# Query steps of graph attention: rings of eight for marks and edge rows, source statistics moved into them, source moments in parts of 15 and 18 units

## The chip, the cores and the metric

The kernel runs on one core of one Trainium2 chip. A core has five engines that run their own instruction streams and meet only at semaphores: TensorE (PE, matmuls and transposes), VectorE (DVE, elementwise work, statistics, scans), ScalarE (ACT, activations), GpSimd (POOL, here the indirect DMAs) and SyncE (SP, here the plain DMAs). The metric is the device time of one execution in microseconds; less is better. Three executions were timed before the change.

## The reference, cut to what matters

A graph has 50,000 nodes with 96 features and 12,500 edges that are sorted by destination. A gated layer of three rounds comes first, and then the layer that the change is in, attention over the edges:

```python
x = x + gated_layer(relu(layernorm(x)), edges)       # three rounds
h = relu(layernorm(x))
Q, K, V = (h @ W + b).reshape(N, 8, 12)              # for Wq, Wk, Wv
E = (edge_attr @ We + be).reshape(-1, 8, 12)
score = K[src] * Q[dst] / sqrt(12) * E
score = exp(clip(score.sum(-1, keepdims=True), -5, 5))
wV = segment_sum(V[src] * score, dst)
Z = segment_sum(score, dst)
x = x + (wV / (Z + 1e-6)).reshape(N, 96)
```

Only nodes that are the destination of some edge change in this last layer.

## The kernel before

The edges are padded to 12,672 and cut into 33 units (`EDGE_UNITS`) of 384 edges, three tiles (`J`) of 128. The attention is the last phase of the program, from about 1312 us of its 1607 on. When it begins, the rows of the destinations stand in `dst_h`, the rows of the sources are still being gathered from `out` into `src_h` by POOL (99 indirect DMAs, one a tile, three of them issued before the phase), and the projected edge features lie in memory as `e_rows`, one block of 128 rows by 288 values a unit.

**Query steps.** They run over the units from the last to the first (`BACK_ORDER`), n = 0 to 32. `destination_stats` (DVE) takes mean and variance sums of each tile with one batch-norm instruction; after unit 8 and after unit 33 of that order a group of 18 small DVE instructions and one that multiplies by `run_ends` turns sums into scale and shift. `norm_destinations` (ACT) writes the normalised rows `hd`, zero except where a run of edges with one destination ends. `turn_destinations` (PE) transposes three tiles. `scan_back` (DVE) is one scan over 384 columns from right to left, `hd_t = mark * earlier + row`, which spreads a destination's row over its run; the marks are `goes_back`, one row broadcast over 96 partitions by a DMA of SP. `project_query` (PE) multiplies by Wq, `query` (ACT) copies to `q_all`, and `query_with_edges` (DVE), two steps behind the scan, multiplies by the edge rows `e`, which SP loads too. `goes_back` and `e` have four buffers each (`NORM_RING`); SP loads the two of step n + 4 when `query_made` has counted step n, which on DVE comes after the scan of step n + 2. On DVE one step reads: scan n, destination statistics while there are any, query n - 2.

**Between the steps.** DVE takes the statistics of 25 source units (`source_stats`, 75 instructions), then their moments (`source_moments(0)`). Only then can ACT normalise the sources (`norm_sources`), and PE transpose and project them to keys and values (`turn_sources`, `project`).

**Source steps.** u = 0 to 32. Each makes on DVE: `carry(u-1)` (a scan forward over the transposed messages, with marks `goes_on`), `messages(u)`, `key_by_query(u+1)`, `scores(u+1)`, `mix_up(u-1)` (three instructions; the last adds into `dst_h` and raises `mixed`), and at its end the statistics of two more source units while there are any; at u = 6 `source_moments(1)` for units 25 to 32. POOL scatters the three tiles of a unit to `out` when `mixed` has counted it, after it has waited until every gather of sources has landed.

DVE, ACT and POOL work strictly in the order of their code. SP sends its loads in this order: the four pairs, eight rows of `goes_on`, then one pair after each `query_made`, then one row of `goes_on` after each `carried`.

Of the kernel before, what the change touches and what calls it, by code (L numbers as in the profile page):

```python
# [25 lines left out]
C = 96  # L26
# [3 lines left out]
P = 128  # L30
J = 3
U = P * J
# [3 lines left out]
EDGE_UNITS = -(-N_EDGES // U)  # L36
# [17 lines left out]
ALU = mybir.AluOpType  # L54
# [43 lines left out]
def build(nc, x, src_col, dst_col, dst_next_col, dst_tile, dst_tile_before, src_tab, rank_tab,  # L98
# [24 lines left out]
    with ExitStack() as ctx:  # L123
        def sb(name, shape, dt=F32, stack=ctx):
            return stack.enter_context(nc.sbuf_tensor(name, shape, dt))
# [1039 lines left out]
        with phase() as st:  # L1165
# [5 lines left out]

            NORM_RING = 4
            NORM_AHEAD = NORM_RING - 1

            src_stats, src_moment = sb("att_src_stats", [P, E_TILES, 6], stack=st), sb("att_src_moment", [P, 5, E_TILES], stack=st)
            dst_stats, dst_moment = sb("att_dst_stats", [P, E_TILES, 6], stack=st), sb("att_dst_moment", [P, 5, E_TILES], stack=st)
            goes_on = ring("goes_on", [M_COLS, U])
            e = [sb(f"att_e{k}", [P, J * C], stack=st) for k in range(NORM_RING)]
            goes_back = [sb(f"att_goes_back{k}", [C, U + 1], stack=st) for k in range(NORM_RING)]
            q_all = sb("att_q_all", [P, E_TILES, C], stack=st)  # L1180
# [22 lines left out]
            in_loaded = [sem(f"att_in_loaded{k}", st) for k in range(RING)]  # L1203
            back_loaded = [sem(f"att_back_loaded{k}", st) for k in range(NORM_RING)]
            e_in = [sem(f"att_e_in{k}", st) for k in range(NORM_RING)]
            BACK_ORDER = list(range(EDGE_UNITS - 1, -1, -1))
            BACK_STARTS, BACK_ENDS = (0, 8), (8, EDGE_UNITS)
            SRC_STARTS, SRC_ENDS = (0, 25), (25, EDGE_UNITS)
            BACK_STEPS, SRC_STEPS = MOMENT_STEPS + 13, MOMENT_STEPS + 12
# [8 lines left out]
            @block.sync  # L1218
            def _(sp):
                def load(i, k):  # L1220
                    if exists(i, k, EDGE_UNITS):
                        sp.dma_start(goes_on[k][:], goes_on_row[0:1, bass.ds((RING * i + k) * U, U)].partition_broadcast(M_COLS)
                                     ).then_inc(in_loaded[k], 16)

                def load_back(n):
                    if n < EDGE_UNITS:
                        v = BACK_ORDER[n]
                        cols = min(U + 1, E_PAD - v * U)
                        sp.dma_start(goes_back[n % NORM_RING][:, 0:cols], goes_on_row[0:1, v * U:v * U + cols].partition_broadcast(C)
                                     ).then_inc(back_loaded[n % NORM_RING], 16)  # L1230
                        sp.dma_start(e[n % NORM_RING][:], e_rows[v * P:(v + 1) * P, :]).then_inc(e_in[n % NORM_RING], 16)

                for n in range(NORM_RING):
                    load_back(n)
                for k in range(RING):
                    load(0, k)
                for n in range(EDGE_UNITS):
                    sp.wait_ge(query_made, n + 1)
                    load_back(n + NORM_RING)

                for u in range(EDGE_UNITS):
                    sp.wait_ge(carried, u + 1)
                    load(u // RING + 1, u % RING)
# [156 lines left out]
            def _(dve):  # L1400
# [82 lines left out]
                def scan_back(n):  # L1483

                    v = BACK_ORDER[n]
                    dve.wait_ge(d_turned, n + 1)
                    dve.wait_ge(back_loaded[n % NORM_RING], 16 * (n // NORM_RING + 1))
                    wait(dve, q_projected, n - 1)
                    wait(dve, scanned_back, n)
                    later = no_later[:] if n == 0 else hd_t[1 - n % 2][0:C, 0:1]  # L1490
                    nc.vector.tensor_tensor_scan(hd_t[n % 2][0:C, ::-1], goes_back[n % NORM_RING][:, U:0:-1], (turn, sums)[n % 2][0:C, U - 1::-1], later,  # L1491
                                                 op0=ALU.mult, op1=ALU.add).then_inc(scanned_back, 1)

                def query_with_edges(n):
                    mine = q_all[:, BACK_ORDER[n] * J:(BACK_ORDER[n] + 1) * J, :]
                    dve.wait_ge(q_copied, n + 1)
                    dve.wait_ge(e_in[n % NORM_RING], 16 * (n // NORM_RING + 1))
                    nc.vector.tensor_tensor(mine, e[n % NORM_RING][:].rearrange("p (j c) -> p j c", j=J), mine, ALU.mult).then_inc(query_made, 1)  # L1498

                for n in range(BACK_ENDS[0]):  # L1500
                    destination_stats(n)
                for n in range(EDGE_UNITS):
                    scan_back(n)
                    for later in range(BACK_ENDS[0] + 4 * n, min(BACK_ENDS[0] + 4 * n + 4, EDGE_UNITS)):
                        destination_stats(later)
                    if n >= 2:
                        query_with_edges(n - 2)
                for n in range(EDGE_UNITS - 2, EDGE_UNITS):
                    query_with_edges(n)
                for u in range(SRC_ENDS[0]):  # L1510
                    source_stats(u)
                source_moments(0)
# [4 lines left out]
                for u in range(EDGE_UNITS):  # L1517
# [8 lines left out]
                    for later in range(SRC_ENDS[0] + 2 * u, min(SRC_ENDS[0] + 2 * u + 2, EDGE_UNITS)):  # L1526
                        source_stats(later)
                    if u == 6:
                        source_moments(1)
# [68 lines left out]
```

## Time and profile before

| | us |
|---|---|
| three executions timed | 1605.19, 1610.95, 1612.19 |
| their median | 1610.95 |
| the profiled execution, its own time | 1608.73 |
| its span, first to last instruction | 1607.00 |
| query steps, first scan to last query product | 1325.6 to 1413.3 |
| statistics and moments of 25 source units | 1413.3 to 1429.9 |
| first messages of the source steps | 1443.3 |
| last scatter ends on POOL | 1595.7 |

The times of the rows are microseconds from the span's start. A timeline lists instructions in order of time, several of one kind merged into one row; what an engine waited for stands in brackets behind the instruction that came after the wait. SPq rows are the moments when SP handed a DMA to its queue. TensorE's clock is granted in two levels, shown as 0.5 (1.2 GHz) and 1.0 (2.4 GHz). A mean over a stretch can lie between.

### The profile page before, as it was taken

The page shows a single profiled execution, that of the slowest core. Times are in us where ns is not written, and L with a number is a line of the kernel's source. Part 1 is how long each engine was busy: PE and PEld are TensorE (multiplying, and loading weights), DVE is VectorE, ACT ScalarE, POOL GpSimd, SP SyncE. Part 2 cuts the span into 40 slices and gives each one's busy share as a digit, 9 for nine tenths or more (in the row PEclk, how much of TensorE's full clock was granted, in tenths as well). Part 3 has the DMA queues.
Part 4 walks back from the last instruction along what each step waited for, and adds up shares of the span by engine and source line. Part 5 has one row for each costly group of instructions (what it writes and reads, how often), then busy time and mean ns, then how long its engine had stood idle before and what let it go on. Part 6 is the DMA issues. An engine that isn't in the chain of part 4 may idle for free. (4 is left out here: it accounts for less than half of the span.)

```text
span 1607.0 us, 26446 instructions
## 1 busy us (share of the span) xinstructions
PE 1392.3 (87%) x6450; PEld 1042.3 (65%) x6450; DVE 1338.3 (83%) x3198; ACT 920.9 (57%) x1996; POOL 738.1 (46%) x735
## 2 busy tenths in 40 slices
PE   3988699999899999999999999999999917936673
PEld 2544577776677777777777777777677715725552
DVE  4878699999878899999977899988878858558884
ACT  1222699999888677777633476666633314623441
POOL 6776277774100067720000068787610037755675
PEclk9966799999999999999999999999999965557875
DMA  6997499999722266654533499999973234611220
GB/s 186 308 304 225 143 250 256 256 258 241 170 67 82 94 188 203 202 181 167 181 119 122 155 290 327 324 326 325 310 200 111 75 109 115 166 41 45 66 64 24
DMA packets 158760, 292.34 MB, mean 182 GB/s; under 512 B 26635, under 2 KB 51463, under 8 KB 158669
## 3 DMA queue, kind: packets, MB, share of 16 engines
q1 hardware_dynamic: 111187, 214.16, 40.0%
q0 software_dynamic: 38016, 66.89, 21.1%
q10 hardware_dynamic: 9466, 10.27, 2.2%
q8 instruction: 35, 0.57, 0.2%
q14 instruction: 56, 0.46, 0.1%
HBM read 171.18 MB, written 121.02 MB: 182 GB/s over the span
## 5 line engine op out<-in xcount | busy, mean ns | idle before, releaser
L875 PE MATMUL gates<-w_h,h_t 97*128 97x288 f32 x2952 | 841.7, 410 | 7.4 <-DVE n L1039 6.1
L875 PEld LDWEIGHTS gates<-w_h,h_t 97*128 97x128 f32 x2952 | 522.9, 190 | 125.7 <-DVE n L1039 16.9
L941 ACT ACTIVATE rz<-gates 128x576 f32<-128x576 f32 x492 | 317.0, 644 | 290.4 <-PE gates L879 176.3
L184 POOL DMA_INDIRECT src_h<-h_table,src_row x198 | 217.6, 1099 | 402.2 <-issue 401.9
L1039 DVE TENSOR_TENSOR n<-gates,rz 128x288 f32<-128x288 f32 x492 | 221.5, 450 | 112.6 <-ACT rz L941 89.4
L889 ACT ACTIVATE h_t<-turn 96x384 f32<-96x384 f32 x492 | 234.5, 477 | 9.9 <-PE turn L844 9.7
L896 ACT ACTIVATE n<-n 128x576 f32<-128x576 f32 (+1 forms) x249 | 167.9, 674 | 49.4 <-DVE n L1054 46.1
L879 PE MATMUL gates<-w_f,agg_t 97*128 97x288 f32 x594 | 193.6, 408 | 0.0
L844 PE MATMUL turn<-ident,rows_a 128*96 128x128 f32 x1083 | 178.8, 273 | 15.0 <-issue 13.4
L1074 DVE TENSOR_TENSOR diff<-rz,diff 128x576 f32<-128x576 f32 (+1 forms) x249 | 183.7, 738 | 0.0
L844 PEld LDWEIGHTS turn<-ident,rows_a 128*96 128x96 f32 x1083 | 126.4, 126 | 87.1 <-issue 38.2
L684 POOL DMA_INDIRECT src_h<-out,src_row x99 | 95.2, 961 | 145.7 <-issue 139.4
L1054 DVE TENSOR_TENSOR n<-aside,n 128x576 f32<-128x576 f32 x189 | 141.1, 747 | 0.0
L879 PEld LDWEIGHTS gates<-w_f,agg_t 97*128 97x128 f32 x594 | 113.4, 191 | 32.0
L1067 DVE TENSOR_TENSOR diff<-rows_a,n 128x576 f32<-128x576 f32 (+1 forms) x166 | 123.1, 742 | 6.4 <-DMA out<-diff 6.3
L184 POOL DMA_INDIRECT dst_h<-in_x,dst_safe x99 | 105.8, 1069 | 46.0 <-issue 26.6
L1253 POOL DMA_INDIRECT out<-dst_h,scatter_idx x99 | 97.3, 982 | 64.2 <-issue 38.7
L813 POOL DMA_DIRECT2D h_table<-diff x66 | 64.2, 973 | 112.1 <-DVE diff L1074 77.6
L193 POOL DMA_INDIRECT src_h<-in_x,src_idx x99 | 93.7, 946 | 34.9 <-issue 29.6
L1030 DVE TENSOR_TENSOR_SCAN agg_t<-run_marks,agg_t,aside 96x384 f32<-96x384 f32 x96 | 96.3, 1003 | 0.0
L487 DVE BATCH_NORM_STATS2 x_stats<-x_rows 128x6 f32<-128x96 f32 x393 | 71.3, 245 | 23.4 <-DMA x_rows<-in_x 23.1
L910 ACT ACTIVATE rows_b<-rows_a,x_moment 128x96 f32<-128x96 f32 x197 | 83.0, 456 | 12.9 <-DMA rows_a<-in_x 12.9
(170 smaller groups left out, 1683.1 us busy)
## 6 DMA issues: line engine op xcount, KB each, us to landing
h_table<-n SPq DMA_DIRECT2D x162, 288.0 KB, 2.9
rows_a<-h_table SPq DMA_DIRECT2D x162, 288.0 KB
x_rows<-in_x SPq DMA_DIRECT2D x65, 288.0 KB
rows_a<-in_x SPq DMA_DIRECT2D x65, 288.0 KB
h_table<-diff POOLq DMA_DIRECT2D x65, 288.0 KB, 6.1
rows_b<-in_x SPq DMA_DIRECT2D x65, 288.0 KB
out<-n SPq DMA_DIRECT2D x65, 288.0 KB, 7.5
out<-diff POOLq DMA_DIRECT2D x65, 288.0 KB, 7.3
```

The source lines that it names most:

```text
L184: nc.gpsimd.indirect_dma_start(dest[:, t], None, table, bass.IndirectOffsetOnAxis(ap=idx[:, t:t + 1], axis=0)).then_inc(done, 16)
L844: last = nc.tensor.transpose(turn[0:C, P * j:P * (j + 1)], state_of(s)[:, s.slot(k), j, :], ident[:])
L875: last = nc.tensor.matmul(gates[par][:, j, 0:G3], h_t[par][:, P * j:P * (j + 1)], w_h[:], start=True, stop=True)
L879: last = nc.tensor.matmul(gates[par][:, j, C:C + G3], agg_t[k % 2][:, P * j:P * (j + 1)], s.weight[:], start=False, stop=True, skip_group_ ...
L889: nc.scalar.activation(h_t[(s.first + k) % 2][0:C, :], turn[0:C, 0:U], ACTF.Relu if s.norm else ACTF.Copy).then_inc(h_t_ready, 1)
L896: nc.scalar.activation(pair_of(n, s, k, w), pair_of(n, s, k, w), ACTF.Tanh).then_inc(n_ready, w)
L941: nc.scalar.activation(rz[:, s.slot(k)], gates[(s.first + k) % 2][:, :, C:G3], ACTF.Sigmoid).then_inc(rz_ready, 1)
L1039: nc.vector.tensor_tensor(n[:, slot], gates[(s.first + k) % 2][:, :, 0:C], rz[:, slot, :, 0:C], ALU.mult).then_inc(mul_done, 1)
L1054: nc.vector.tensor_tensor(pre, aside[:, 0:G3].unsqueeze(1).to_broadcast([P, w, G3]), pre, ALU.add).then_inc(pre_ready, w)
L1067: nc.vector.tensor_tensor(out_, h_, n_, ALU.subtract).then_inc(diff_done, w)
L1074: nc.vector.tensor_tensor(d, rz[:, slot:slot + w, :, C:2 * C], d, ALU.mult).then_inc(zdiff_done, w)
L1253: nc.gpsimd.indirect_dma_start(out, bass.IndirectOffsetOnAxis(ap=scatter_idx[:, t:t + 1], axis=0), dst_h[:, t], None, bounds_check=N_NODES ...
```

## The change

Five things change, all in the attention phase. `BACK_RING` gives `goes_back` and `e` eight buffers each. SP loads eight pairs first; after that it sends the marks of step n + 8 when the scan of step n is done, and the edge rows of step n + 6 when the query product of step n - 2 is done. The first eight rows of `goes_on` go out behind all of these instead of ahead of most. Fifteen source units (45 statistics instructions) move into the query steps, one unit in each even step from 4 to 32. The parts of the moments become 15 and 18 units, so the source steps 0 to 8 carry two units of statistics each, where steps 0 to 3 did, and the second moments come at step 8 instead of 6.

```diff
-            NORM_RING = 4
+            NORM_RING, BACK_RING = 4, 8
...
-            e = [sb(f"att_e{k}", [P, J * C], stack=st) for k in range(NORM_RING)]
-            goes_back = [sb(f"att_goes_back{k}", [C, U + 1], stack=st) for k in range(NORM_RING)]
+            e = [sb(f"att_e{k}", [P, J * C], stack=st) for k in range(BACK_RING)]
+            goes_back = [sb(f"att_goes_back{k}", [C, U + 1], stack=st) for k in range(BACK_RING)]
...
-            SRC_STARTS, SRC_ENDS = (0, 25), (25, EDGE_UNITS)
+            SRC_STARTS, SRC_ENDS = (0, 15), (15, EDGE_UNITS)
...
-                for n in range(NORM_RING):
+                def load_edges(n):
+                    if n < EDGE_UNITS:
+                        v, slot = BACK_ORDER[n], n % BACK_RING
+                        sp.dma_start(e[slot][:], e_rows[v * P:(v + 1) * P, :]).then_inc(e_in[slot], 16)
+
+                for n in range(BACK_RING):
                     load_back(n)
+                    load_edges(n)
+                for n in range(EDGE_UNITS):
+                    sp.wait_ge(scanned_back, n + 1)
+                    load_back(n + BACK_RING)
+                    if n >= 2:
+                        sp.wait_ge(query_made, n - 1)
+                        load_edges(n - 2 + BACK_RING)
                 for k in range(RING):
                     load(0, k)
-                for n in range(EDGE_UNITS):
-                    sp.wait_ge(query_made, n + 1)
-                    load_back(n + NORM_RING)
...
                     if n >= 2:
                         query_with_edges(n - 2)
+                    if n >= 4 and n % 2 == 0:
+                        source_stats((n - 4) // 2)
                 for n in range(EDGE_UNITS - 2, EDGE_UNITS):
                     query_with_edges(n)
-                for u in range(SRC_ENDS[0]):
-                    source_stats(u)
                 source_moments(0)
...
-                    if u == 6:
+                    if u == 8:
                         source_moments(1)
```

SP's queue at the head of the query steps; the number in a name is the buffer. Before:

```order
L1229 DMA att_goes_back3<-goes_on 96x385
L1231 DMA att_e3<-e_rows 128x288
L1222 DMA att_goes_on0<-goes_on 104x384
...
L1222 DMA att_goes_on7<-goes_on 104x384
L1229 DMA att_goes_back0<-goes_on 96x385
L1231 DMA att_e0<-e_rows 128x288
```

The same place now:

```order
L1229 DMA att_goes_back3<-goes_on 96x385
L1235 DMA att_e3<-e_rows 128x288
L1229 DMA att_goes_back4<-goes_on 96x385
...
L1235 DMA att_e7<-e_rows 128x288
L1229 DMA att_goes_back0<-goes_on 96x385
L1229 DMA att_goes_back1<-goes_on 96x385
L1229 DMA att_goes_back2<-goes_on 96x385
L1235 DMA att_e0<-e_rows 128x288
```

Four more pairs stand where the rows of `goes_on` stood, and from the second round on the marks run two loads ahead of the edge rows.

DVE at the end of the query steps, from the scan of step 31 (`att_hd_t1`) to the first instruction of the source moments. Before:

```order
L1491 SCALAR_TENSOR_TENSOR att_hd_t1<-att_goes_back3,att_hd_t0,att_sums 96x384
L1498 TENSOR_TENSOR att_q_all<-att_e1,att_q_all 128x288
L1491 SCALAR_TENSOR_TENSOR att_hd_t0<-att_goes_back0,att_hd_t1,att_turn 96x384
L1498 TENSOR_TENSOR att_q_all<-att_e2,att_q_all 128x288
L1498 TENSOR_TENSOR att_q_all<-att_e3,att_q_all 128x288
L1498 TENSOR_TENSOR att_q_all<-att_e0,att_q_all 128x288
L1413 BN_STATS att_src_stats<-src_h 128x6 x75
L314 TENSOR_TENSOR att_src_moment<-att_src_stats 128x75
```

The same place now, with the statistics of step 30 ahead of it:

```order
L1421 BN_STATS att_src_stats<-src_h 128x6 x3
L1499 SCALAR_TENSOR_TENSOR att_hd_t1<-att_goes_back7,att_hd_t0,att_sums 96x384
L1506 TENSOR_TENSOR att_q_all<-att_e5,att_q_all 128x288
L1499 SCALAR_TENSOR_TENSOR att_hd_t0<-att_goes_back0,att_hd_t1,att_turn 96x384
L1506 TENSOR_TENSOR att_q_all<-att_e6,att_q_all 128x288
L1421 BN_STATS att_src_stats<-src_h 128x6 x3
L1506 TENSOR_TENSOR att_q_all<-att_e7,att_q_all 128x288
L1506 TENSOR_TENSOR att_q_all<-att_e0,att_q_all 128x288
L314 TENSOR_TENSOR att_src_moment<-att_src_stats 128x45
```

The block of 75 is gone; three stand in every second step, and the moments are taken over 45 columns.

DVE in source step 4, from the mix of unit 3 to the messages of unit 5. Before:

```order
L1462 TENSOR_TENSOR att_mix1<-att_back,att_z_inv1 128x288
L1467 TENSOR_TENSOR dst_h<-dst_h,att_mix1 128x288
L1454 SCALAR_TENSOR_TENSOR att_sum_t0<-att_goes_on4,att_sum_t1,att_sums 104x384
L1444 TENSOR_TENSOR att_msg1<-att_proj1,att_msg1 128x2x96
L1444 TENSOR_TENSOR att_msg1<-att_proj1,att_msg1 128x96
```

The same place now:

```order
L1470 TENSOR_TENSOR att_mix1<-att_back,att_z_inv1 128x288
L1475 TENSOR_TENSOR dst_h<-dst_h,att_mix1 128x288
L1421 BN_STATS att_src_stats<-src_h 128x6 x6
L1462 SCALAR_TENSOR_TENSOR att_sum_t0<-att_goes_on4,att_sum_t1,att_sums 104x384
L1452 TENSOR_TENSOR att_msg1<-att_proj1,att_msg1 128x2x96
L1452 TENSOR_TENSOR att_msg1<-att_proj1,att_msg1 128x96
```

Six statistics instructions stand ahead of the scan there, as they do in the steps up to 8.

## Rows read from the trace of the kernel before

**Rows 1.** Timeline of POOL: start, duration, instruction, idle time before it.

```profile
1433.27 0.94 POOL L684 DMA_INDIRECT src_h<-out,src_row  x1 [0.30 <-issue]
1451.54 1.02 POOL L1253 DMA_INDIRECT out<-dst_h,scatter_idx  x1 [17.33 <-DVE dst_h L1467]
...
1593.39 0.98 POOL L1253 DMA_INDIRECT out<-dst_h,scatter_idx  x1 [0.30 <-issue]
1594.68 0.98 POOL L1253 DMA_INDIRECT out<-dst_h,scatter_idx  x1 [0.30 <-issue]
```

**Rows 2.** Timeline of DVE in the source steps: scans, statistics, second moments.

```profile
1451.47 0.99 DVE L1454 TENSOR_TENSOR_SCAN att_sum_t<-att_goes_on,att_sum_t,att_sums 104x384 f32<-104x384 f32 x1
...
1455.67 1.05 DVE L1413 BATCH_NORM_STATS2 att_src_stats<-src_h 128x6 f32<-128x96 f32 x6
1456.63 1.00 DVE L1454 TENSOR_TENSOR_SCAN att_sum_t<-att_goes_on,att_sum_t,att_sums 104x384 f32<-104x384 f32 x1
...
1474.58 0.19 DVE L314 TENSOR_TENSOR att_src_moment<-att_src_stats 128x24 f32<-128x24 f32 x1
...
1478.12 1.01 DVE L1454 TENSOR_TENSOR_SCAN att_sum_t<-att_goes_on,att_sum_t,att_sums 104x384 f32<-104x384 f32 x1
...
1482.34 1.01 DVE L1454 TENSOR_TENSOR_SCAN att_sum_t<-att_goes_on,att_sum_t,att_sums 104x384 f32<-104x384 f32 x1
```

**Rows 3.** Who waited for the tile of marks `att_goes_back`, in total us and times.

```profile
  DVE att_hd_t L1491: 24.7, 25
...
DMA to landing us min/median/max: 2.7/3.2/4.1
```

**Rows 4.** Timeline of PE in the query steps.

```profile
1380.33 1.60 PE L1281 MATMUL att_proj<-w_q_sb,att_hd_t 97*128 97x96 f32 x6 [0.48 <-DVE att_hd_t L1491]
1381.72 0.85 PE L1274 MATMUL att_sums<-ident,att_hd 128*96 128x128 f32 x3
1382.36 1.43 PE L1281 MATMUL att_proj<-w_q_sb,att_hd_t 97*128 97x96 f32 x6
...
1408.53 1.59 PE L1281 MATMUL att_proj<-w_q_sb,att_hd_t 97*128 97x96 f32 x6 [0.22 <-DVE att_hd_t L1491]
1410.81 1.60 PE L1281 MATMUL att_proj<-w_q_sb,att_hd_t 97*128 97x96 f32 x6 [0.68 <-DVE att_hd_t L1491]
```

**Rows 5.** The whole timeline where the later query steps begin.

```profile
1353.59 1.01 DVE L1491 TENSOR_TENSOR_SCAN att_hd_t<-att_goes_back,att_hd_t,att_turn 96x384 f32<-96x384 f32 x1 [1.17 <-DMA att_goes_back<-goes_on]
...
1354.66 1.60 PE L1281 MATMUL att_proj<-w_q_sb,att_hd_t 97*128 97x96 f32 x6 [0.21 <-DVE att_hd_t L1491]
```

**Rows 6.** Groups of DVE and ACT between 1353.5 and 1410: busy us, mean ns.

```profile
L1491 DVE TENSOR_TENSOR_SCAN att_hd_t<-att_goes_back,att_hd_t,att_turn 96x384 f32<-96x384 f32 x13 | 13.1, 1009 | 12.6 <-DMA att_goes_back<-goes_on 12.6
L1498 DVE TENSOR_TENSOR att_q_all<-att_e,att_q_all 128x288 f32<-128x288 f32 x24 | 10.3, 430 | 0.0
...
L1349 ACT ACTIVATE att_hd<-dst_h,att_dst_moment 128x96 f32<-128x96 f32 x69 | 26.9, 456 | 0.0
L1357 ACT ACTIVATE att_q_all<-att_proj 128x288 f32<-128x288 f32 x24 | 9.8, 409 | 20.5 <-PE att_proj L1281 20.5
```

**Rows 7.** Timeline between query steps and source steps.

```profile
1413.26 12.06 DVE L1413 BATCH_NORM_STATS2 att_src_stats<-src_h 128x6 f32<-128x96 f32 x75
...
1425.36 0.29 DVE L314 TENSOR_TENSOR att_src_moment<-att_src_stats 128x75 f32<-128x75 f32 x1
...
1429.95 4.40 ACT L1338 ACTIVATE att_hs<-src_h,att_src_moment 128x96 f32<-128x96 f32 x12 [17.10 <-DVE att_src_moment L344]
...
1443.33 0.52 DVE L1444 TENSOR_TENSOR att_msg<-att_proj,att_msg 128x192 f32<-128x192 f32 x2 [4.94 <-ACT att_msg L1385]
```

**Rows 8.** Stretches: length, busy us of PE, PEld, DVE, ACT, POOL, clock, DMA share, GB/s.

```profile
84.50:112.00 27.50, 27.19 (x64) 13.68 (x65) 19.80 (x107) 6.45 (x14) 20.75 (x22) 0.51 1.03 304
1353.00:1412.00 59.00, 53.74 (x226) 44.95 (x225) 34.37 (x51) 34.99 (x96) 44.66 (x48) 0.50 0.62 162
1504.50:1514.50 10.00, 6.09 (x41) 5.15 (x42) 8.59 (x26) 5.38 (x17) 7.17 (x8) 0.99 0.22 69
```

More of the change, by code:

```diff
@@ L1203, in build @@
             in_loaded = [sem(f"att_in_loaded{k}", st) for k in range(RING)]
-            back_loaded = [sem(f"att_back_loaded{k}", st) for k in range(NORM_RING)]
-            e_in = [sem(f"att_e_in{k}", st) for k in range(NORM_RING)]
+            back_loaded = [sem(f"att_back_loaded{k}", st) for k in range(BACK_RING)]
+            e_in = [sem(f"att_e_in{k}", st) for k in range(BACK_RING)]
             BACK_ORDER = list(range(EDGE_UNITS - 1, -1, -1))
             BACK_STARTS, BACK_ENDS = (0, 8), (8, EDGE_UNITS)
-            SRC_STARTS, SRC_ENDS = (0, 25), (25, EDGE_UNITS)
+            SRC_STARTS, SRC_ENDS = (0, 15), (15, EDGE_UNITS)
             BACK_STEPS, SRC_STEPS = MOMENT_STEPS + 13, MOMENT_STEPS + 12
@@ L1226, in load_back @@
                     if n < EDGE_UNITS:
-                        v = BACK_ORDER[n]
+                        v, slot = BACK_ORDER[n], n % BACK_RING
                         cols = min(U + 1, E_PAD - v * U)
-                        sp.dma_start(goes_back[n % NORM_RING][:, 0:cols], goes_on_row[0:1, v * U:v * U + cols].partition_broadcast(C)
-                                     ).then_inc(back_loaded[n % NORM_RING], 16)
-                        sp.dma_start(e[n % NORM_RING][:], e_rows[v * P:(v + 1) * P, :]).then_inc(e_in[n % NORM_RING], 16)
-                for n in range(NORM_RING):
-                    load_back(n)
+                        sp.dma_start(goes_back[slot][:, 0:cols], goes_on_row[0:1, v * U:v * U + cols].partition_broadcast(C)
+                                     ).then_inc(back_loaded[slot], 16)
+                def load_edges(n):
+                    if n < EDGE_UNITS:
+                        v, slot = BACK_ORDER[n], n % BACK_RING
+                        sp.dma_start(e[slot][:], e_rows[v * P:(v + 1) * P, :]).then_inc(e_in[slot], 16)
+                for n in range(BACK_RING):
+                    load_back(n)
+                    load_edges(n)
[5 more added lines that the diff above has]
+                        load_edges(n - 2 + BACK_RING)
                 for k in range(RING):
                     load(0, k)
-                for n in range(EDGE_UNITS):
-                    sp.wait_ge(query_made, n + 1)
-                    load_back(n + NORM_RING)
                 for u in range(EDGE_UNITS):
@@ L1486, in scan_back @@
                     dve.wait_ge(d_turned, n + 1)
-                    dve.wait_ge(back_loaded[n % NORM_RING], 16 * (n // NORM_RING + 1))
+                    dve.wait_ge(back_loaded[n % BACK_RING], 16 * (n // BACK_RING + 1))
                     wait(dve, q_projected, n - 1)
@@ L1490, in scan_back @@
                     later = no_later[:] if n == 0 else hd_t[1 - n % 2][0:C, 0:1]
-                    nc.vector.tensor_tensor_scan(hd_t[n % 2][0:C, ::-1], goes_back[n % NORM_RING][:, U:0:-1], (turn, sums)[n % 2][0:C, U - 1::-1], later,
+                    nc.vector.tensor_tensor_scan(hd_t[n % 2][0:C, ::-1], goes_back[n % BACK_RING][:, U:0:-1], (turn, sums)[n % 2][0:C, U - 1::-1], later,
                                                  op0=ALU.mult, op1=ALU.add).then_inc(scanned_back, 1)
@@ L1496, in query_with_edges @@
                     dve.wait_ge(q_copied, n + 1)
-                    dve.wait_ge(e_in[n % NORM_RING], 16 * (n // NORM_RING + 1))
-                    nc.vector.tensor_tensor(mine, e[n % NORM_RING][:].rearrange("p (j c) -> p j c", j=J), mine, ALU.mult).then_inc(query_made, 1)
+                    dve.wait_ge(e_in[n % BACK_RING], 16 * (n // BACK_RING + 1))
+                    nc.vector.tensor_tensor(mine, e[n % BACK_RING][:].rearrange("p (j c) -> p j c", j=J), mine, ALU.mult).then_inc(query_made, 1)
                 for n in range(BACK_ENDS[0]):
```

## The prediction

> **What bounds the kernel now.** I read the end first. POOL gives the last gather of sources at 1433.27, then sits idle for 17.33 us until DVE's first `dst_h` lets it scatter at 1451.54; the last scatter starts at 1594.68 [rows 1]. A scatter takes 1.29 from start to start when nothing holds it, so a unit of three would need 3.87 us, and the 33 units 127.6; the stretch took 143.1 to the start of the last, so DVE paces it. On DVE one light source step takes 4.22 us (scan to scan, 1478.12 to 1482.34) and one with statistics 5.16 (1451.47 to 1456.63) [rows 2]. Whatever lets the source steps begin earlier therefore moves the end by as much, until POOL itself is the bound.
>
> Next I looked at what comes before them. The first messages start at 1443.33, 13.4 us after the source moments are there (1429.95), and those follow a block of 75 statistics of 12.06 us, which nothing overlaps that the end needs [rows 7]. Ahead of it are the query steps. There 25 scans waited for their marks, 24.7 us in all, and a load lands 3.2 us (median) after its issue [rows 3]: with four buffers and the release behind the query product, a load goes out only about two steps ahead of its scan. The projections give the pace: step 8 starts at 1354.66 and step 31 at 1408.53, 23 steps in 53.87 us, 2.34 each [rows 4, 5]. But PE is busy 53.74 of 59 us there at a clock of 0.50 [rows 8], so the 24.7 us are not all to be had. Where two scans were ready, projection followed projection in 2.03 us (1380.33 to 1382.36), with the transposes between them and no idle time [rows 4]. That is PE's floor at this clock.
>
> **The change, part by part.** The sum is made against the profiled execution, 1608.73 us (span 1607.00 and 1.73 around it); the median of the three runs lies 2.2 above it.
>
> *Rings of eight.* A load now has about eight steps, some 16 us, against its 3.2, so scans no longer wait for marks if the DMA engines carry the stream. Next late is PE. The other engines fit below 2.03: ACT's two groups are 26.9 and 9.8 us over 24 steps, 1.53 a step; DVE has a scan of 1.01 and a product of 0.43, 1.44 [rows 6]. Steps 8 to 31: 23 x (2.34 - 2.03) = 7.1 us off. Step 32 now follows at 2.28 (1410.81 behind 1408.53) [rows 4]; with no transposes left between, PE needs 2.03 less 0.64 for these, 1.39, so 0.9 off. The near end is 0, if the steps stay at 2.34; the far end is a PE at the upper clock (a rival). I take 2.03, since PE rows show it. Only the release moves on SP; the loads are the same in bytes and number. A loss is left out here, because no load is issued later than it was: the marks of a step go out behind the scan eight steps back, its edge rows behind the product eight back, where both went behind the product four back.
>
> *Fifteen units of statistics in the query steps.* One instruction costs 12.06/75 = 0.161 us, a unit 0.48, the 15 units 7.2. From step 8 on they lie beside PE: DVE comes to 1.44 + 0.48 = 1.92 in an even step, under 2.03, and 1.44 in an odd one. Price if that cover fails: 13 units, 6.3 us. The units of steps 4 and 6 lie in steps where DVE works without a gap on destination statistics, so they cost 0.96 there; against that the scan of step 8 loses its wait of 1.17 for marks [rows 5], but the transposes and the normalising ahead of it, which wait for the second destination moments, come 0.48 later, so I charge 0.2 net to the start of step 8. Each unit waits for its gathers: POOL gives one tile each 1.25 us, 3.75 a unit, and started about 30 us before step 4, so they have landed. Queued behind such a wait would be the next scan.
>
> *The block.* 75 instructions leave: 12.06 off. The moments over 45 columns: 75 columns took 4.59 (1425.36 to 1429.95) [rows 7], 24 took 3.54 (1474.58 to 1478.12) [rows 2], so about 3.97: 0.6 off.
>
> *Source steps.* Statistics stand in nine steps instead of four: 5 x (5.16 - 4.22) = 4.7 on, all on DVE's path, none hidden. The second moments over 54 columns, between the same two rows 4.16: 0.6 on. They come at step 8; the first unit that needs them is 15, normalised four steps ahead in step 11, so ACT does not wait.
>
> *Rows of `goes_on`.* Eight loads of SP move from the head of the queue behind the query steps, about 1403. The first carry needs the first of them some 20 us later, and SP has nothing else to do. Cost nothing; if that cover were gone, one landing, 3.2.
>
> *POOL.* First mix at about 1430, last gather landed at about 1437 (1433.27, its 0.94, and a landing like the 3.2): POOL starts 7 us late, but wins 5.16 - 3.87 = 1.3 a step and has caught up at step 6. POOL alone could end no earlier than 1437 + 127.6 = 1565, 31 us before now, so it does not cap this sum.
>
> *Sum.* -7.1 - 0.9 + 0.2 - 12.06 - 0.6 + 4.7 + 0.6 = -15.2. The profiled execution would come to 1593.5, and beside the median of 1610.95 the kernel to **1595.8**.
>
> **The rivals.**
> *PE goes to the upper clock.* With the waits gone PE works without a gap in the query steps. Then DVE sets the pace at 1.44 + 0.24 = 1.68 (half a unit of statistics a step): 23 x (2.03 - 1.68) = 8.1 more off, 1587.7; POOL still catches up. For it: in ten us of the source steps the clock is 0.99, behind work of PE at the lower one [rows 8]. Against it: in the stretch from 84.5 to 112 PE was busy 27.19 of 27.5 us and the clock stayed at 0.51, and between 1353 and 1412 it never left 0.50 at a share of 91% [rows 8]. The Trainium skill ("TensorE: Matmul & The Clock Gate", Part 1) says that the throttled state is the default and that sustained matmul work releases it; by that rule this rival would be the forecast, with 1587.7. The early stretch speaks against it here.
> *Throughput, not lead.* If the waits come from DMA engines that are full, eight buffers change nothing and the steps stay at 2.34: 8.0 of the sum fall away, 1603.8. For it: a share of 0.62 with gathers beside the loads. Against it: 162 GB/s there, 304 in the early stretch [rows 8].
> *The cover fails.* The statistics delay scans that PE needs, 6.3 back: 1602.1. It decides from the point where DVE's even step passes PE's; the margin is 2.03 - 1.92 = 0.11, a thin one, though odd steps give 0.59 to the next.
> *The gathers slip: slower.* The pairs now come early and in a heap, and share the DMA engines with POOL's gathers. POOL may not scatter before the last gather has landed. POOL's own stream of 127.6 then sets the end as soon as the landing comes after about 1453, and the kernel is slower than before when it comes after 1595.7 - 127.6 = 1468, 31 us later than now, that is at 1.57 us a gather instead of 1.25. At 1.7, the last lands near 1480 and the kernel takes 1623. For it only the sharing; against it that POOL gives gathers 0.30 apart throughout [rows 1], waiting for nothing, and that the pairs' bytes are the same.
>
> **How the numbers follow.** The forecast, 1595.8, has 0.60, and with it goes a spread of some 4 us for the pace of PE between 2.03 and 2.2. The upper clock has 0.13, throughput 0.12, the failed cover 0.10, the gathers 0.05. The range takes in the upper clock, the failed cover and throughput, 1587 to 1604.5, and leaves out the gathers and the tails. About 0.5% is what a measurement of this kernel tells from no change, 8 us: faster is under 1602.9. The forecast, the upper clock and half of the failed cover lie below that, 0.78; I take 0.02 off because the runs before differ by 7 us among themselves: 0.76. The gathers are slower only where they land well past 1468, 0.03. The rest, 0.21, is the same.
>
> **What would show it.** In the profile after: the waits of the scans for marks go from 24.7 us to under 5; the starts of two projections are 2.03 apart, at a clock of 0.50, and the query steps end at about 1405.5. The source moments end at about 1409.5, the first messages start at about 1423. Nine source steps take 5.16, the scan behind the second moments starts at about 1471, and the last scatter at about 1579.5. Wrong if scans wait for marks as long as now, if projections wait for scans behind statistics, if the clock leaves 0.50 in the query steps, or if POOL's first scatter comes later than 1453.

## The result, and the profile after

The changed kernel takes **1583.86 us** (median of four runs, 1579.54 to 1589.70), the kernel before in the same comparison 1609.32: a ratio of 0.9848, with a 95% interval of 0.9819 to 0.9876. The prediction said 1595.8 in a range of 1587.0 to 1604.5. The direction was right; the gain of 25.5 us is 10 us larger than forecast, and the time lies below the range.

The profiled execution of the kernel after took 1589.70 us (span 1588.0), the longest of its four. In it the attention, counted from DVE's first fill of memory, starts at 1314.52 and not at 1312.55: those 2 us arise ahead of anything that was changed. From that fill on, the two profiled executions compare so:

| stretch | before, us | after, us | difference | predicted |
|---|---|---|---|---|
| first fill to the projection of step 8 | 42.11 | 42.42 | +0.3 | +0.2 |
| projection of step 8 to that of step 31 | 53.87 | 40.85 | -13.0 | -7.1 |
| step 31 to step 32 | 2.28 | 1.27 | -1.0 | -0.9 |
| step 32 to the first messages | 32.52 | 19.47 | -13.1 | -12.7 |
| first messages to the last scatter | 151.35 | 157.06 | +5.7 | +5.3 |

With 14.1 us behind the last scatter in both, and the 2.0 ahead of the first fill, that is the whole difference of 19.0. One row is far off: the query steps.

The view of the tile of marks in the kernel after: who kept its readers waiting, and the landing. The line for DMA, 24.7 us at 25 scans before [rows 3], is gone; what is left is a wait of DVE for PE's transposes.

```profile
its engine sat idle before it (us, times) until:
  PE att_turn L1282: 6.8, 10
...
DMA to landing us min/median/max: 2.8/3.4/3.9
```

PE and its weight loads (PEld) in two query steps of the kernel after, at the lower clock (start, duration, instruction):

```profile
1371.66 1.40 PEld L1289 LDWEIGHTS att_proj<-w_q_sb,att_hd_t 97*128 97x128 f32 x6
1371.87 1.43 PE L1289 MATMUL att_proj<-w_q_sb,att_hd_t 97*128 97x96 f32 x6
1372.89 0.63 PEld L1282 LDWEIGHTS att_turn<-ident,att_hd 128*96 128x96 f32 x3
1373.10 0.85 PE L1282 MATMUL att_turn<-ident,att_hd 128*96 128x128 f32 x3
1373.53 1.40 PEld L1289 LDWEIGHTS att_proj<-w_q_sb,att_hd_t 97*128 97x128 f32 x6
1373.74 1.44 PE L1289 MATMUL att_proj<-w_q_sb,att_hd_t 97*128 97x96 f32 x6
```

The weight load of a projection starts 0.21 us ahead of its first matmul, under the transposes, and projections are 1.87 apart, not 2.03. The pair from which the prediction read 2.03 [rows 4], now with its weight loads, in the kernel before:

```profile
1380.33 1.35 PEld L1281 LDWEIGHTS att_proj<-w_q_sb,att_hd_t 97*128 97x128 f32 x6 [0.91 <-DVE att_hd_t L1491]
...
1382.19 1.37 PEld L1281 LDWEIGHTS att_proj<-w_q_sb,att_hd_t 97*128 97x128 f32 x6
```

The first of the two had waited for its scan, so its weight load and its matmul both start at 1380.33 and the load is not covered; its matmuls take 1.60 instead of 1.43. The second has its load 0.17 ahead. The 2.03 thus held one uncovered load that a steady row of projections doesn't have.

Stretches of the kernel after (length, busy us of PE, PEld, DVE, ACT, POOL, granted clock, DMA share, GB/s), and PE in the second of them:

```profile
1356.50:1389.50 33.00, 33.00 (x162) 32.63 (x161) 28.20 (x63) 26.78 (x74) 25.02 (x27) 0.50 0.74 199
1389.50:1398.00 8.50, 6.89 (x53) 5.53 (x52) 8.50 (x21) 6.77 (x19) 6.57 (x7) 1.00 0.32 76
```

```profile
1391.74 0.91 PE L1289 MATMUL att_proj<-w_q_sb,att_hd_t 97*128 97x96 f32 x6 [0.52 <-DVE att_hd_t L1499]
1392.48 0.49 PE L1282 MATMUL att_sums<-ident,att_hd 128*96 128x128 f32 x3
1393.01 0.91 PE L1289 MATMUL att_proj<-w_q_sb,att_hd_t 97*128 97x96 f32 x6
1393.75 0.49 PE L1282 MATMUL att_turn<-ident,att_hd 128*96 128x128 f32 x3
1394.76 0.91 PE L1289 MATMUL att_proj<-w_q_sb,att_hd_t 97*128 97x96 f32 x6 [0.51 <-DVE att_hd_t L1499]
```

For 33 us PE is busy without a gap at 1.2 GHz, then the clock is 2.4 GHz for the last steps, and DVE, busy 8.50 of 8.50, sets the pace: 1.27 us and 1.75 us in turn, 1.51 a step. DVE in a step with statistics there:

```profile
1391.96 1.00 DVE L1499 TENSOR_TENSOR_SCAN att_hd_t<-att_goes_back,att_hd_t,att_turn 96x384 f32<-96x384 f32 x1
1392.88 0.42 DVE L1506 TENSOR_TENSOR att_q_all<-att_e,att_q_all 128x288 f32<-128x288 f32 x1
1393.23 0.56 DVE L1421 BATCH_NORM_STATS2 att_src_stats<-src_h 128x6 f32<-128x96 f32 x3
1393.72 0.99 DVE L1499 TENSOR_TENSOR_SCAN att_hd_t<-att_goes_back,att_hd_t,att_sums 96x384 f32<-96x384 f32 x1
```

From start to start these cost 0.92, 0.35 and 0.49, each less than its duration.

DVE and ACT between query steps and source steps, and DVE's second moments, in the kernel after; they answer to [rows 7] and [rows 2]:

```profile
1401.08 0.23 DVE L314 TENSOR_TENSOR att_src_moment<-att_src_stats 128x45 f32<-128x45 f32 x1
1404.91 0.21 DVE L344 SCALAR_TENSOR_TENSOR att_src_moment<-att_src_moment 128x45 f32<-128x45 f32 x1
1405.15 4.40 ACT L1346 ACTIVATE att_hs<-src_h,att_src_moment 128x96 f32<-128x96 f32 x12 [4.48 <-DVE att_src_moment L344]
...
1418.53 0.52 DVE L1452 TENSOR_TENSOR att_msg<-att_proj,att_msg 128x192 f32<-128x192 f32 x2 [4.94 <-ACT att_msg L1393]
```

```profile
1452.60 0.99 DVE L1462 TENSOR_TENSOR_SCAN att_sum_t<-att_goes_on,att_sum_t,att_sums 104x384 f32<-104x384 f32 x1
...
1457.77 0.99 DVE L1462 TENSOR_TENSOR_SCAN att_sum_t<-att_goes_on,att_sum_t,att_sums 104x384 f32<-104x384 f32 x1
...
1463.05 0.25 DVE L314 TENSOR_TENSOR att_src_moment<-att_src_stats 128x54 f32<-128x54 f32 x1
...
1467.36 1.01 DVE L1462 TENSOR_TENSOR_SCAN att_sum_t<-att_goes_on,att_sum_t,att_sums 104x384 f32<-104x384 f32 x1
1471.58 1.01 DVE L1462 TENSOR_TENSOR_SCAN att_sum_t<-att_goes_on,att_sum_t,att_sums 104x384 f32<-104x384 f32 x1
```

The block is gone, the moments take 4.07 (1401.08 to 1405.15; 3.97 estimated), nine steps take 5.17 and the light ones 4.22, the second moments 4.31 (4.16 estimated).

POOL in the kernel after; it answers to [rows 1]:

```profile
1434.77 0.94 POOL L684 DMA_INDIRECT src_h<-out,src_row  x1 [0.30 <-issue]
1439.07 1.02 POOL L1261 DMA_INDIRECT out<-dst_h,scatter_idx  x1 [3.36 <-DMA src_h<-out,src_row]
...
1472.46 0.98 POOL L1261 DMA_INDIRECT out<-dst_h,scatter_idx  x1 [2.75 <-DVE dst_h L1475]
...
1476.68 0.98 POOL L1261 DMA_INDIRECT out<-dst_h,scatter_idx  x1 [0.66 <-issue]
```

The first scatter no longer waits for DVE (17.33 us before) but for the landing of the last gather. POOL catches up with DVE at 1472, behind the second moments, and from there DVE paces it again, with 0.66 instead of 0.30 ahead of each unit.

### The profile page after: what moved, and what is told of

The parts are those of the page before. It is cut to its first block and busy times, and to the rows that moved or that the text cites. A ratio compares the mean times of both kernels' runs of the same rounds, so it can differ in the third digit from the quotient of the medians.

```text
span 1588.0 us, 26452 instructions
## 1 busy us (share of the span) xinstructions
PE 1380.0 (87%) x6450; PEld 1039.7 (65%) x6450; DVE 1338.5 (84%) x3198; ACT 921.5 (58%) x1996; POOL 736.6 (46%) x735
## 5 line engine op out<-in xcount | busy, mean ns | idle before, releaser
L844 PE MATMUL turn<-ident,rows_a 128*96 128x128 f32 x1083 | 178.8, 273 | 14.6 <-issue 13.1
```

What stands on the lines that cost most here:

```text
L844: last = nc.tensor.transpose(turn[0:C, P * j:P * (j + 1)], state_of(s)[:, s.slot(k), j, :], ident[:])
```

## The experiments

Three questions: are the two parts of the change worth what the table says, and do they add; what made the query steps faster than forecast, the pace at 1.2 GHz or the change of clock; and what bounds the kernel now. In the lines below, offsets are counted from DVE's first fill of the attention, since that moment itself lies between 1308.4 and 1315.9 in the profiles. The rings alone, the statistics alone, the four buffers and the kernel after again ran beside 12 runs of the kernel before (median 1609.39); the two kernels with filled gaps, the block of ten and the statistics ahead of the mix beside 13 (1609.47); the old release and both edits together beside 7 (1609.44).

**The rings alone.** The kernel after with the statistics put back:

```
-            SRC_STARTS, SRC_ENDS = (0, 15), (15, EDGE_UNITS)
+            SRC_STARTS, SRC_ENDS = (0, 25), (25, EDGE_UNITS)
...
-                    if n >= 4 and n % 2 == 0:
-                        source_stats((n - 4) // 2)
...
+                for u in range(SRC_ENDS[0]):
+                    source_stats(u)
                 source_moments(0)
...
-                    if u == 8:
+                    if u == 6:
```

> Only the rings of eight and the new order of SP's loads; the statistics stay a block of 75 and the moments stay in parts of 25 and 8 units. Theory 1 (the waits for marks hid a PE that needs 1.87 us a step at the lower clock): projections start 1.87 apart, no scan waits for marks, and 23 steps save 23 x (2.34 - 1.87) = 10.8 us, the last one 1 more: about 1597 beside 1609; up to 8 less where the clock goes up in the query steps. Theory 2 (PE needs 2.03, as predicted, and the rest of the gain of the change came from the statistics): about 1601.

Measured: 1592.08 us, 0.9900 (0.9880 to 0.9919), 17.3 off. Steps 8 to 31 take 32.90 us (1350.04 to 1382.94); behind the rise of the clock, with no statistics between them, projections are 1.27 to 1.37 apart. The waits for marks are gone. But DVE's block of statistics now meets gathers that have not landed:

```profile
1386.03 11.10 DVE L1421 BATCH_NORM_STATS2 att_src_stats<-src_h 128x6 f32<-128x96 f32 x69
1398.64 0.58 DVE L1421 BATCH_NORM_STATS2 att_src_stats<-src_h 128x6 f32<-128x96 f32 x3 [1.51 <-DMA src_h<-out,src_row]
1402.31 0.58 DVE L1421 BATCH_NORM_STATS2 att_src_stats<-src_h 128x6 f32<-128x96 f32 x3 [3.09 <-DMA src_h<-out,src_row]
```

It loses 4.6 us to them. With 25 units in the first part, POOL's gathers become a bound as soon as the query steps are fast.

**The statistics alone.** The kernel before, with 15 units in the query steps and parts of 15 and 18; rings and loads as before.

```
-            SRC_STARTS, SRC_ENDS = (0, 25), (25, EDGE_UNITS)
+            SRC_STARTS, SRC_ENDS = (0, 15), (15, EDGE_UNITS)
...
+                    if n >= 4 and n % 2 == 0:
+                        source_stats((n - 4) // 2)
...
-                for u in range(SRC_ENDS[0]):
-                    source_stats(u)
...
-                    if u == 6:
+                    if u == 8:
```

> Rings of four and the old order of loads; 15 units of statistics in the query steps, parts of 15 and 18 units. Theory 1 (the waits for marks, 24.7 us, cover the 7.2 us of statistics): query steps stay at 2.34, the block's 12.06 and 0.6 of moments go, 5.3 come back in the source steps: 7.4 off, about 1602. Theory 2 (the statistics delay the scans and with them the release of the buffers): 13 units of 0.48 on the path, 6.3 back, about 1608.

Measured: 1602.65 us, 0.9957 (0.9940 to 0.9974), 6.7 off. Steps 8 to 31 take 54.57, 0.7 more than before, and the waits for marks are still there. The view of the tile of marks (who waited for it, and what DVE waited for):

```profile
  DVE att_hd_t L1491: 15.7, 13
...
  issue: 4.8, 9
```

The 13 are scans of even steps. The 9 of odd steps, which the view puts to no releaser, start within 0.1 us of the landing of their marks in the trace too, so about 20.5 us of waits are left of 24.7. The 4.2 us that went are most of the 6.3 us of statistics from step 8 on: these stood in waits that were there anyway. The two parts give 17.3 and 6.7, 24.0 in sum, against 24.7 for the kernel after beside the same runs of the kernel before. That they add so well is in part chance: without statistics the steps run faster behind the rise (1.27 to 1.37 against 1.51), and the block then loses 4.6 us to gathers.

**Four buffers, the new release.** Is it the depth or the moment of the release?

```
-            NORM_RING, BACK_RING = 4, 8
+            NORM_RING, BACK_RING = 4, 4
```

> The changed kernel with four buffers instead of eight, and the new order of SP's loads kept: marks for step n + 4 go out behind scan n, edge rows for step n + 2 behind the product of step n - 2. Theory 1 (what counts is that a load goes out about four steps, 7 us, ahead of its scan, over twice its 3.4 us to landing): no scan waits for marks, the same time as with eight, about 1584. Theory 2 (eight buffers are needed): scans wait for marks again and steps are 2.34 apart, about 12 us more, 1596.

Measured: 1583.53 us, 0.9843 (0.9822 to 0.9864): the same as with eight. The tile of marks names no wait for its loads, but one of the waits that it puts to PE is a wait for marks:

```profile
  PE att_turn L1282: 4.8, 6
...
DMA to landing us min/median/max: 2.8/3.6/5.6
```

```profile
1379.04 0.31 SPq L1229 DMA_DIRECT2D att_goes_back<-goes_on  x1
...
1384.67 1.01 DVE L1499 TENSOR_TENSOR_SCAN att_hd_t<-att_goes_back,att_hd_t,att_sums 96x384 f32<-96x384 f32 x1 [0.52 <-PE att_turn L1282]
```

The load handed over at 1379.04 is the slowest, 5.6 us, and lands at 1384.6; the transposes that this scan reads had ended at 1383.3. From hand-over to scan the marks have 5.0 us or more here from step 8 on, 11.0 or more in the two profiles of the kernel after. Four are enough for a usual load, with nothing to spare for a slow one.

**Eight buffers, the old release.** The counterpart, run later: both loads of a step go out behind the query product.

```
                 for n in range(EDGE_UNITS):
-                    sp.wait_ge(scanned_back, n + 1)
+                    sp.wait_ge(query_made, n + 1)
                     load_back(n + BACK_RING)
-                    if n >= 2:
-                        sp.wait_ge(query_made, n - 1)
-                        load_edges(n - 2 + BACK_RING)
+                    load_edges(n + BACK_RING)
```

> The kernel after with its rings of eight, but marks and edge rows of a step both go out behind the query product, eight steps back, as the kernel before released them four back. First theory (a load needs a lead of more than its 3 us, however it comes by it): scans do not wait for marks, 1582 to 1588, as with four buffers and the new release. Rival (the release behind the scan is what counts): waits for marks of 5 us or more return, 1590 or more.

Measured: 1585.11 us, 0.9848 (0.9832 to 0.9865), and no waits for marks. Either half of the edit suffices: marks take 3.6 us to land (median) in the profiles of both, and they go out 5.0 us or more ahead of the scan with four buffers and the new release, 7.7 or more with eight and the old. Both kernels keep the third part of the edit, the rows of `goes_on` behind the query steps. No run tests it alone, but in the kernel before SP had handed these rows over by 1319.4, and its next marks, at 1334.51, waited for their release; the 25 late scans come after that.

**The kernel after again**, unchanged, to see whether the clock rises at the same place.

> The changed kernel once more, for a second profile of it. Theory 1 (in the query steps the clock goes up at a moment that differs from run to run, and each step after it takes 1.52 instead of 1.87 us): another share of the query steps at the upper clock, and a time that differs from 1589.7 by 0.35 us for each step more or less; 1580 to 1590. Theory 2 (the runs differ elsewhere in the program): the same 17 steps at the lower clock, and the difference stands ahead of 1310 us.

Measured: 1584.74 us, 0.9852 (0.9829 to 0.9875). Its stretches in the query steps:

```profile
1353.00:1364.50 11.50, 11.50 (x58) 11.38 (x57) 9.87 (x24) 9.54 (x28) 8.76 (x10) 0.50 0.73 207
1364.50:1389.00 24.50, 20.61 (x153) 16.62 (x152) 24.50 (x57) 22.55 (x65) 18.71 (x20) 1.00 0.70 188
```

The clock rose behind six gapless steps here, behind seventeen in the first profile. At the lower clock projections are again 1.87 apart (1353.02, 1354.88, 1356.75). Steps 8 to 31 take 36.72; the offset of the last scatter is 257.2, against 261.1 in the first profile and 282.1 before. The first profile was the one in which the clock rose late: in the profiles of the five other kernels without waits for marks and without filled gaps it rose behind five to nine gapless steps, and steps 8 to 31 took 37.4 to 38.0 us in the four of them that have statistics in these steps.

**PE's gaps filled.** If the clock rises because PE's gaps are gone, filling the gaps ahead of step 8 must bring it earlier. Transposes of the identity go into a bank of PSUM that nothing reads then.

```
+                def fill(times):
+                    for _ in range(times):
+                        nc.tensor.transpose(back[:, 0:P], ident[:], ident[:])
...
                 for n in range(EDGE_UNITS):
+                    if n in (3, 4, 5, 6):
+                        fill(4)
                     project_query(n)
+                    if n == 6:
+                        fill(24)
```

> The kernel after, with idle time of PE in query steps 3 to 8 filled by transposes of the identity into a bank of PSUM that nothing reads then: 4 of them (0.85 us) ahead of the projections of steps 3 to 6, 24 (about 5 us) while PE waits for the second destination moments. First theory (PE's clock rises some time after idle time of PE ends): the upper clock comes near step 8 in every run, steps 8 to 31 take about 1.51 us each, 34.7 in all, instead of 38 to 41: 2 to 6 us less than the kernel after, 1578 to 1582. Rival (the moment of the rise has nothing to do with the idle time ahead of step 8): the rise comes as in the kernel after, 10 to 35 us behind step 8, and the time stays at 1584.

Measured: 1582.31 us, 0.9836 (0.9817 to 0.9855). The clock is up before step 8 and stays up for all the steps:

```profile
1349.50:1388.50 39.00, 31.77 (x228) 25.24 (x228) 38.75 (x92) 34.60 (x99) 29.86 (x31) 1.00 0.71 186
```

Steps 8 to 31 take 35.05 (1350.78 to 1385.83), 1.52 each, and the first messages come at an offset of 97.4, against 104.0 and 99.6 in the two profiles of the kernel after. So filling PE's idle time brings the rise forward; the kernel with both edits, further below, shows it a second time (steps 8 to 31 in 35.05 again). The median is only 1.6 to 2.4 us lower, inside the spread of the runs.

**The same in the kernel before**, where marks still come late: two such transposes ahead of each projection from step 9 on.

```
...
                 for n in range(EDGE_UNITS):
+                    if n > 8:
+                        fill(2)
                     project_query(n)
```

> The kernel before, with two such transposes (0.43 us at the lower clock) ahead of each projection from step 9 on, where PE waits for scans that wait for marks. First theory (the waits for marks also hold the clock down, because they leave PE idle): the clock is 1.0 in a part of the query steps though the marks still come late, waits for marks stay above 15 us, and the time is 1600 to 1609. Rival (idle time of PE has no part in it): the clock stays at 0.50, a step takes 1.87 + 0.43 = 2.30 us or more, 2.4 to 2.7 with the waits left, and the time is 1610 to 1618.

Measured: 1608.09 us, 0.9992 (0.9981 to 1.0003). The clock does rise, in parts of the query steps:

```profile
1365.50:1375.50 10.00, 6.64 (x52) 5.45 (x50) 6.14 (x9) 7.23 (x20) 7.56 (x9) 0.99 0.67 164
1386.00:1403.00 17.00, 10.76 (x83) 9.10 (x83) 9.51 (x14) 10.56 (x29) 12.77 (x14) 0.99 0.67 163
```

and yet steps 8 to 31 take 54.68, 2.38 each, because the scans wait for their marks as before:

```profile
  DVE att_hd_t L1497: 25.9, 25
```

Inside the two stretches at the upper clock steps are still 2.3 apart (1366.66 to 1375.86 for four, 1388.21 to 1402.04 for six). So the higher clock without the marks is worth nothing: in the kernel before the lead of the loads was the bound, and PE's speed only the next one behind it.

**A block of ten units.** The kernel after, parts of 25 and 8 again, fifteen units in the query steps and ten as a block ahead of the first moments:

```
-            SRC_STARTS, SRC_ENDS = (0, 15), (15, EDGE_UNITS)
+            SRC_STARTS, SRC_ENDS = (0, 25), (25, EDGE_UNITS)
...
+                for u in range(15, SRC_ENDS[0]):
+                    source_stats(u)
                 source_moments(0)
...
-                    if u == 8:
+                    if u == 6:
```

> The kernel after, but ten of the eighteen late units are taken as a block ahead of the first source moments; parts of 25 and 8, second moments at step 6, as in the kernel before. First theory (the prices of the prediction hold): 30 instructions, 4.8 us, and 0.6 for wider moments are added, five source steps become light (4.8 off) and the second moments narrower (0.6 off): 0.0, near 1584. Rival (statistics in source steps are partly hidden there, or the parts of 15 and 18 cost something besides): 2 to 5 us from it, slower if hidden, faster if there is another cost.

Measured: 1587.94 us, 0.9867 (0.9849 to 0.9884), 3 to 4 us slower than the kernel after and not equal. First messages to last scatter take 151.8, 5.2 to 5.7 less than the kernel after (157.1 and 157.6), as both terms said; but on top of its 4.8 the block waits 5.4 for gathers in its last units. The view of DVE's tile of statistics in this kernel:

```profile
  DMA src_h<-out,src_row: 5.4, 3
```

The neutral forecast missed on that. It shows what the parts of 15 and 18 are good for: the first moments need only gathers that landed long before.

**Statistics ahead of the mix.** In each source step after the first DVE waits 0.46 us for z from ACT; the statistics can stand in that wait. One of these waits in the kernel after:

```profile
1455.59 0.30 DVE L1468 RECIPROCAL att_z_inv<-att_z_inv 128x24 f32<-128x24 f32 x1 [0.46 <-ACT att_z_inv L1388]
```

```
+                    for later in range(SRC_ENDS[0] + 2 * u, min(SRC_ENDS[0] + 2 * u + 2, EDGE_UNITS)):
+                        source_stats(later)
                     if u:
                         mix_up(u - 1)
-                    for later in range(SRC_ENDS[0] + 2 * u, min(SRC_ENDS[0] + 2 * u + 2, EDGE_UNITS)):
-                        source_stats(later)
```

> The kernel after, with the statistics of the source steps ahead of the mix instead of behind it. First theory (what a unit of statistics costs in a source step is all on DVE's path): DVE waits 0.46 us there for z from ACT, and the statistics of 0.97 now cover that wait, so nine steps go from 5.17 to 4.71 us: 4.1 us off, near 1580.5 against the 1584 of the kernel after. Rival (ACT's z moves back with the statistics, or POOL's scatters pace these steps): steps stay at 5.17 and the time at 1584.

Measured: 1581.20 us, 0.9818 (0.9798 to 0.9837). A step with statistics takes 4.61 (scan to scan; 5.17 in the kernel after, 4.71 expected), and the reciprocal follows them at once:

```profile
1437.83 1.01 DVE L1462 TENSOR_TENSOR_SCAN att_sum_t<-att_goes_on,att_sum_t,att_sums 104x384 f32<-104x384 f32 x1
...
1440.29 1.05 DVE L1421 BATCH_NORM_STATS2 att_src_stats<-src_h 128x6 f32<-128x96 f32 x6
1441.26 0.29 DVE L1468 RECIPROCAL att_z_inv<-att_z_inv 128x24 f32<-128x24 f32 x1
...
1442.44 1.01 DVE L1462 TENSOR_TENSOR_SCAN att_sum_t<-att_goes_on,att_sum_t,att_sums 104x384 f32<-104x384 f32 x1
```

First messages to last scatter take 152.8, 4.3 less than in the first profile of the kernel after; the medians differ by 2.7 to 3.5.

**Both edits together**, to see what bounds the kernel now.

> The kernel after with both edits that made it faster: statistics of the source steps ahead of the mix, and PE's idle time of steps 3 to 8 filled. First theory (POOL's own stream is now the bound): POOL's first scatter, which waits for the last gather to land, starts about 125 us behind the first fill of memory of the attention, and the last follows 127.6 later with no idle time on POOL between: offset 252.5 to 253.5, near 1579 to 1580, so the two gains of about 4 and 5 do not add. Rival (DVE still sets the end): the gains add, offset near 251 or less, 1577 or less, and POOL still waits for DVE's results near the end.

Measured: 1580.04 us, 0.9813 (0.9795 to 0.9832), the fastest of all. POOL in it, ends left out:

```profile
1439.29 1.02 POOL L1261 DMA_INDIRECT out<-dst_h,scatter_idx  x1 [3.38 <-DMA src_h<-out,src_row]
1440.62 1.00 POOL L1261 DMA_INDIRECT out<-dst_h,scatter_idx  x1 [0.30 <-DVE dst_h L1483]
...
1566.05 0.98 POOL L1261 DMA_INDIRECT out<-dst_h,scatter_idx  x1 [0.31 <-issue]
```

From 1439.29 to 1566.05 it issues 99 scatters, 98 intervals of 1.29, and no idle time ahead of any of them is over 0.31. The offset of the last is 253.1, as the first theory said. The two gains don't add: POOL's gathers and scatters, one after the other, are the bound, and the kernel after is about 4 us above it. With the statistics ahead of the mix alone, POOL already gave the first 72 scatters without more idle time than this.

## Why the prediction was wrong

- **Waits for marks:** right. They went from 24.7 us to none, and the rival that the DMA engines were full falls: at 199 GB/s and a share of 0.74 a load still lands in 3.4 us. The reason "eight steps of lead" was wider than needed, as four buffers with the earlier release do the same but for one wait of 0.52 us.
- **PE's pace in the query steps, the term of the rings: the step that failed.** The prediction took 2.03 us a projection ("That is PE's floor at this clock") and a clock that stays at 0.50; both halves missed. The floor is 1.87 at 1.2 GHz, so the term should have been 23 x (2.34 - 1.87) = 10.8 instead of 7.1. The two rows from which 2.03 was read were next to each other, but the first had just waited; its weight load lay open. The rows of PEld would have shown it, and [rows 4] hold the right floor too: the first projection takes 1.60 and its transposes start 1.39 behind it, 0.21 of overlap; the second takes 1.43, less 0.21 is 1.22, and the transposes lead the next projection by 0.64 when nothing is late (1381.72 to 1382.36), 1.86 together.
- **The clock, the other and larger half: a rival at 0.13 that came true in part.** In the first profile it took another 2.2 us off (43.0 at 1.87 throughout, 40.85 measured), in the second one 6.3 (36.72), and 5.0 to 5.6 in the four other kernels with statistics in these steps and no filled gaps. With the floor alone the corrected sum would be near 1592, inside the range. With 5.0 to 6.3 us of the clock as well, and 1.6 because the kernel before took 1609.32 in the comparison and not 1610.95, it comes to 1584.2 to 1585.5, beside 1583.86 and 1584.74 measured. A clock that leaves 0.50 in the query steps was one of the prediction's own signs of being wrong. The forecast weighed the early stretch [rows 8], busy 27.19 of 27.5 at a clock of 0.51, as evidence that a gapless PE stays at the lower clock. It doesn't in the query steps: the clock rose in both profiles of the kernel after and in every other kernel without waits for marks, and stayed at 0.50 in the kernel before and in the one with the statistics alone. The Trainium skill ("TensorE: Matmul & The Clock Gate", Part 1) has sustained matmul work release the throttle; the runs with filled gaps agree (1.00 from before step 8, against 0.50 until 1389.5). The 33 us without a gap at 0.50 in the first profile, like the early stretch, do not, and there the measurement decides.
- **The price of that rival** was too high as well: 1.68 a step was worked out from durations, 1.009 + 0.430 + 0.24. DVE's instructions overlap by 0.07 to 0.08 us, as the four rows of DVE above show. Measured were 1.27 and 1.75, 1.51 on average.
- **The cover of the statistics:** held at the lower clock, where an even step still ends with PE busy throughout. At the upper one it does not: a unit adds 0.48 to its step (1.75 against 1.27), as the price of that rival had it.
- **Block and first moments:** -13.1 against -12.66. **Source steps and second moments:** +5.7 against +5.3. Both right, and the block of ten confirms the second.
- **Gathers:** the rival of a late last gather didn't come; it lands within 4.3 us of its start at 1434.77. But gathers do bound a first part of 25 units once the query steps are fast (4.6 and 5.4 us of waits in the two kernels that have one), which the prediction had no term for.
- **Rows of `goes_on`:** right. SP handed them over from 1399.46 to 1402.34, the first carry came at 1421.06, and none waited for them.
- **POOL:** said to start 7 us behind the first mix and to catch up at step 6. It started 13 us behind (1425.80, 1439.07), since the query steps became shorter and the gathers did not, and caught up at step 8; in the second profile only at step 16 (1498). The end was still DVE's in both. (99 scatters at 1.29 are 127.7, not 127.6; at POOL's own pace the first and the last start were 126.8 apart.)

## What to carry to other kernels

A pace is read from the third or fourth of a row of equal steps, never from a pair of which the first has just waited: there the weight load is open. Start to start is the price of an instruction in a full queue; its duration is too long by the overlap. A stall taken away in front of PE also changed here what clock PE was granted, so a forecast of such a change needs both clocks as main cases, and the second bound behind them (here DVE at 1.51 us a step, then POOL's stream of 126.8 us) caps what either can give. Where a wait is put to an engine that had long been done, look at the landing of the load before calling a ring deep enough.

## What the runs showed of the hardware

The same kernel met the upper clock at different places: behind six gapless query steps in one profile, behind seventeen in another. Filling PE's idle time with work of no use raised the clock to 1.00 even where PE's own work came late (10 us and 17 us of the query steps in the filled kernel before, none in the kernel before). Why the rise comes after 11 us in one execution and 33 in another, and why the early stretch [rows 8] stayed at 0.51, stays open; no run here tells it.
